# The first loads of a four-layer graph network on two queues, the first adjacency in chunks, and TensorE given products of a zero tile

## The diff under test

Adjacency 0 is loaded in four pieces, one for each chunk, with a semaphore each: chunks 0 and 1 on SyncE's queue, chunks 2 and 3 on ScalarE's. The second weight and the biases of layer 0 move to ScalarE's queue. The weights of layer 1 become loads of their own ahead of those of layers 2 to 6, and item 2 waits for them alone, item 4 for the others. GpSimd sets adjacency 0's diagonal chunk by chunk and tells VectorE of each; batch 1's power -1/2 now follows that in GpSimd's stream. On VectorE the rows of batch 1 move behind the masks of item 0's chunks 0 and 1, and a tile of zeros is written first. TensorE multiplies that tile three times at the start, and twice more once batch 0's variance is ready, before its first transposes; the results are not used.

```diff
--- before.py
+++ after.py
@@ -190,10 +190,13 @@
             return Y[0:P, c // 2, (c % 2) * (D + 1):(c % 2 + 1) * (D + 1)]
 
 
-        start_loaded, first_loaded, layers_loaded, consts_loaded = (
-            sem("start_loaded"), sem("first_loaded"), sem("layers_loaded"), sem("consts_loaded"))
+        start_loaded, first_loaded, next_loaded, layers_loaded, consts_loaded = (
+            sem("start_loaded"), sem("first_loaded"), sem("next_loaded"), sem("layers_loaded"),
+            sem("consts_loaded"))
         x_loaded = [sem(f"x_loaded{a}") for a in range(LANES)]
         adjT_loaded = [sem(f"adjT_loaded{a}") for a in range(LANES)]
+        chunk_loaded = [sem(f"chunk_loaded{c}") for c in range(C)]
+        chunk_set, warm_ready = sem("chunk_set"), sem("warm_ready")
         adjN_loaded = [sem(f"adjN_loaded{a}") for a in range(LANES)]
         adj3_loaded = [sem(f"adj3_loaded{i}") for i in range(4)]
         out_stored = [sem(f"out_stored{i}") for i in range(2)]
@@ -238,8 +241,11 @@
         start_loads = [(ident[:], t["ident"]), (bq[:], t["bq"]), (wqT[:, 0], t["wqT"][:, 0]),
                        (w0T[:, 0], t["w0T"][:, 0])]
         first_loads = [(w1T[:, 0], t["w1T"][:, 0]), (b0[:], t["b0"]), (b1[:], t["b1"])]
-        layer_loads = [(wqT[:, 1:], t["wqT"][:, 1:]), (w0T[:, 1:], t["w0T"][:, 1:]),
-                       (w1T[:, 1:], t["w1T"][:, 1:]),
+        next_loads = [(wqT[:, 1], t["wqT"][:, 1]), (w0T[:, 1], t["w0T"][:, 1]),
+                      (w1T[:, 1], t["w1T"][:, 1])]
+        next_value = 16 * len(next_loads)
+        layer_loads = [(wqT[:, 2:], t["wqT"][:, 2:]), (w0T[:, 2:], t["w0T"][:, 2:]),
+                       (w1T[:, 2:], t["w1T"][:, 2:]),
                        (wfT[:], t["wfT"]), (bf_rows[:], t["bf_rows"])]
         const_loads = [
             (adj25, t["adj25"]), (eye, t["eye"]), (gmask, t["gmask"]),
@@ -416,6 +422,8 @@
                 def q_product(n):
                     l, m = layer_of(n), batch_of(n)
                     if n == LANES:
+                        pe.wait_ge(next_loaded, next_value)
+                    if n == 2 * LANES:
                         pe.wait_ge(layers_loaded, layers_value)
                     if l == 0:
                         when_emptied(pe, ("xT", m))
@@ -769,6 +777,15 @@
                                      stop=True)
                         fills_bank(ins, ("wa",))
 
+                def warm_up(count):
+
+                    for i in range(count):
+                        mm(M[0:P, 0:N], E[0][:, 0:P], E[0][:], start=True, stop=True)
+
+                pe.wait_ge(warm_ready, 1)
+                warm_up(3)
+                pe.wait_ge(var_ready[LN_IN], 1)
+                warm_up(2)
                 pe.wait_ge(start_loaded, start_value)
                 input_transpose(0, "TR")
                 for p in range(PAIRS):
@@ -860,9 +877,14 @@
                     a, p = m % LANES, m // LANES
                     if p >= 2:
                         sp.wait_ge(S_ready, C * item(m - 2 * LANES, LAYERS - 1) + C)
-                    if p >= 1:
-                        sp.wait_ge(adjT_loaded[a], 16 * p)
+                    if m > LANES:
+                        sp.wait_ge(adjT_loaded[a], 16 * (p - (a == 0)))
                     sp.dma_start(adjT[a][p % 2][0:P], adjT_rows[m]).then_inc(adjT_loaded[a], 16)
+
+                def load_first_adjT(c):
+
+                    sp.dma_start(adjT[0][0][0:P, c, :], adjT_rows[0][:, c, :])\
+                        .then_inc(chunk_loaded[c], 16)
 
                 def load_adjN(m):
                     a, p = m % LANES, m // LANES
@@ -902,10 +924,11 @@
                 load_x(0)
                 for to, src in start_loads[2:]:
                     sp.dma_start(to, src).then_inc(start_loaded, 16)
-                load_adjT(0)
-                for to, src in first_loads:
-                    sp.dma_start(to, src).then_inc(first_loaded, 16)
+                for c in range(2):
+                    load_first_adjT(c)
                 load_adjT(1)
+                for to, src in next_loads:
+                    sp.dma_start(to, src).then_inc(next_loaded, 16)
                 for to, src in layer_loads:
                     sp.dma_start(to, src).then_inc(layers_loaded, 16)
                 for to, src in const_loads:
@@ -971,13 +994,19 @@
                 def set_diagonal(m):
 
                     a, p = m % LANES, m // LANES
-                    pool.wait_ge(adjT_loaded[a], 16 * (p + 1))
+                    if m:
+                        pool.wait_ge(adjT_loaded[a], 16 * (p + a))
                     for c in range(C):
+                        if m == 0:
+                            pool.wait_ge(chunk_loaded[c], 16)
                         rows = adjT[a][p % 2][0:P, c, chunk(c)]
                         ins = nc.gpsimd.affine_select(rows, rows, pattern=[[-1, P]],
                                                       compare_op=ALU.not_equal, fill=1.0, base=0,
                                                       channel_multiplier=1)
-                    ins.then_inc(diag_set, 1)
+                        if m == 0:
+                            ins.then_inc(chunk_set, 1)
+                    if m:
+                        ins.then_inc(diag_set, 1)
 
                 def inverse_std(s, m):
 
@@ -1085,9 +1114,9 @@
                         group_inverse()
 
                 inverse_std(LN_IN, 0)
+                set_diagonal(0)
                 inverse_std(LN_IN, 1)
-                for a in range(LANES):
-                    set_diagonal(a)
+                set_diagonal(1)
                 pool.wait_ge(layers_loaded, layers_value)
                 for a in range(LANES):
                     add_final_bias(a)
@@ -1122,6 +1151,11 @@
                 for to, src in start_loads[:2]:
                     act.dma_start(to, src).then_inc(start_loaded, 16)
                 act.dma_start(X[:, 1], x_rows[1]).then_inc(x_loaded[1], 16)
+                for c in range(2, C):
+                    act.dma_start(adjT[0][0][0:P, c, :], adjT_rows[0][:, c, :])\
+                        .then_inc(chunk_loaded[c], 16)
+                for to, src in first_loads:
+                    act.dma_start(to, src).then_inc(first_loaded, 16)
                 nc.scalar.preload_act_table(ACT.Sigmoid)
 
                 def q_out(n):
@@ -1550,8 +1584,10 @@
 
                 def mask(n, c):
                     m = batch_of(n)
-                    if layer_of(n) == 0 and c == 0:
-                        dve.wait_ge(diag_set, m + 1)
+                    if n == 0:
+                        dve.wait_ge(chunk_set, c + 1)
+                    elif layer_of(n) == 0 and c == 0:
+                        dve.wait_ge(diag_set, m)
                     dve.wait_ge(sig_ready, C * n + c + 1)
                     tt(S[:, c, :], S[:, c, :], adjT[m % LANES][m // LANES % 2][0:P, c, :],
                        ALU.mult).then_inc(S_ready, 1)
@@ -1858,6 +1894,8 @@
                         norm_columns(3)
                     mask(n, 0)
                     mask(n, 1)
+                    if n == 0:
+                        ln_rows(LN_IN, 1)
 
                     if p >= 4 and k in (1, 2, 3):
                         conv_out(r, (k - 1,))
@@ -1875,9 +1913,10 @@
                         attention_weights()
                         fusion_max()
 
-                for m in range(LANES):
-                    input_stats(m)
-                    ln_rows(LN_IN, m)
+                nc.vector.memset(E[0][:], 0.0).then_inc(warm_ready, 1)
+                input_stats(0)
+                ln_rows(LN_IN, 0)
+                input_stats(1)
                 for p in range(PAIRS):
                     for k in range(STEPS):
                         half(p, k)
```

## The program it belongs to

```python
# x: (16, 500, 128), adj: (16, 500, 500), f32
def layer0(x, adj, W_attn, b_attn, W0, b0, W1, b1, Wf, bf):
    adj = adj.at[:, idx, idx].set(1.0)
    for l in range(7):
        x0 = x
        q = x @ W_attn[l].T + b_attn[l]
        s = sigmoid(einsum('bid,bjd->bij', q, x))
        s = (s + 1e-5 * eye) * adj
        s = s / sum(s, axis=-1, keepdims=True)
        x = einsum('bij,bjd->bid', s, x)
        x = relu(x @ W0[l].T + b0[l])
        x = relu(x @ W1[l].T + b1[l]) + x0
    return x @ Wf.T + bf

for layer in (layer0, graph_attention, grouped_conv, relative_conv):
    h = maximum(layernorm(x), 0)          # layernorm over the 128 features
    x = x + layer(h)
```

## Baseline

| | |
|---|---|
| median of 3 runs | 1416.6 us (1416.39 to 1416.92) |
| the profiled execution | 1416.8 us, span 1414.9 us |
| TensorE matmul, weight load, VectorE, ScalarE, GpSimd | 98%, 73%, 66%, 59%, 12% of the span |
| chain of waits: TensorE, DMA, SyncE's queue | 93%, 1%, 1% |
| x of a batch, one adjacency | 250.0 KB, 976.6 KB |
| x of batch 0, of batch 1 at VectorE | 5.68 us, 12.19 us |
| transposes of batch 1 on TensorE | at 18.68 us, 0.59 us |
| first weights for item 2 and later: SyncE issues | 9.71 us to 18.62 us |

### One profiled run, no edit

The page is one execution under the profiler, slowest core; times in us unless marked ns, Lnnn a source line. Parts: engine busy times, 40 slices in busy tenths (PEclk is TensorE's granted clock), DMA queues, the critical chain, the costliest instruction groups (busy, mean ns, idle before and its releaser), DMA issues.

```text
span 1414.9 us, 22908 instructions
## 1 busy us (share of the span) xinstructions
PE 1384.6 (98%) x8508; PEld 1030.5 (73%) x8508; DVE 936.2 (66%) x2762; ACT 830.8 (59%) x1478; POOL 167.7 (12%) x212
## 2 busy tenths in 40 slices
PE   6999999999999999999999999999999999998998
PEld 4666767777777767777777777777777777776797
DVE  3666776667665876567766677665766567566774
ACT  3444457654676458664575646765467644677673
POOL 1011000010001110111111101111011110011122
PEclk9999999999999999999999999999999999999999
DMA  6300100020001210022000220002100111001031
GB/s 174 121 18 1 63 11 1 11 89 31 2 1 65 83 39 1 0 78 87 9 30 3 85 78 14 24 21 85 61 9 30 39 60 53 8 30 46 35 105 47
DMA packets 45128, 61.83 MB, mean 44 GB/s; under 512 B 2289, under 2 KB 44378, under 8 KB 45018
## 3 DMA queue, kind: packets, MB, share of 16 engines
q1 hardware_dynamic: 43715, 59.78, 12.2%
q10 hardware_dynamic: 1303, 0.58, 0.1%
HBM read 56.06 MB, written 4.10 MB: 43 GB/s over the span
## 4 chain that ended last, share of the span: by engine, by line
PE 93%; DVE 2%; ACT 2%; SPq 1%; DMA 1%; issue 1%
PE Y L455 27%; PE L L445 25%; PE M L472 8%; PE Z L434 7%; PE M L426 7%; PE L L513 4%; PE M L464 3%; PE L L633 3%; PE L L505 2%; PE L L521 1%; DMA bf_rows<-in_bf_rows 1%; PE L L487 1%; PE L L629 1%; PE L L601 1%; SPq L910 1%
## 5 line engine op out<-in xcount | busy, mean ns | idle before, releaser
L445 PE MATMUL L<-qT,xT 128*125 128x500 f32 x896 | 431.4, 583 | 0.0
L455 PEld LDWEIGHTS Y<-zaug,S 125*125 125x125 f32 x3584 | 408.5, 187 | 11.2 <-issue 11.1
L455 PE MATMUL Y<-zaug,S 125*125 125x129 f32 x3584 | 416.5, 273 | 0.0
L1556 DVE TENSOR_TENSOR S<-S,adjT 125x500 f32<-125x500 f32 x448 | 301.2, 690 | 121.1 <-ACT S L1140 111.4
L1140 ACT ACTIVATE S<-L 125x500 f32<-125x500 f32 x448 | 253.5, 587 | 45.9 <-PE L L445 45.8
L1563 DVE SCALAR_TENSOR_TENSOR ysum<-zaug,Y 125x258 f32<-125x258 f32 x224 | 95.0, 424 | 202.7 <-PE Y L455 202.2
L445 PEld LDWEIGHTS L<-qT,xT 128*125 128x125 f32 x896 | 150.2, 188 | 103.0 <-issue 85.7
L1147 ACT ACTIVATE tT<-M,b 128x500 f32<-128x500 f32 x112 | 75.8, 677 | 145.4 <-PE M L464 145.2
L1136 ACT ACTIVATE zaug<-Z 125x512 f32<-125x512 f32 x112 | 66.9, 597 | 152.8 <-PE Z L434 152.4
L987 POOL TENSOR_TENSOR rstd<-var_eps,neg_half 125x4 f32<-125x4 f32 (+1 forms) x66 | 71.8, 1088 | 669.9 <-DVE var_eps L1455 578.9
L434 PEld LDWEIGHTS Z<-w0T,xT 128*125 128x125 f32 x896 | 113.6, 189 | 36.1 <-issue 36.1
(11 more groups left out here) (250 smaller groups left out, 1391.7 us busy)
## 6 DMA issues: line engine op xcount, KB each, us to landing
adjT<-in_adjT SPq DMA_DIRECT2D x18, 976.6 KB
adjN<-in_adj SPq DMA_DIRECT2D x16, 976.6 KB
adj<-in_adjT SPq DMA_DIRECT2D x14, 976.6 KB
X<-in_x SPq DMA_DIRECT2D x15, 250.0 KB
out_x<-X SPq DMA_DIRECT2D x14, 250.0 KB
w1g<-in_w1g SPq DMA_DIRECT2D x1, 640.0 KB
w2g<-in_w2g SPq DMA_DIRECT2D x1, 640.0 KB
wqT<-in_wqT SPq DMA_DIRECT2D x1, 384.0 KB
```

Source lines behind the costliest of these rows:

```text
L445: mm(LOGIT[c], x_of(n)[:, chunk(c)], qT[:], start=True, stop=True)\
L455: ins = mm(y_out(ic), S[:, jc, chunk(ic)], zaug[a][:, jc, :], start=(jc == 0), stop=(jc == C - 1))
L1556: tt(S[:, c, :], S[:, c, :], adjT[m % LANES][m // LANES % 2][0:P, c, :], ALU.mult).then_inc(S_ready, 1)
```

## Forecast, written ahead of the run

TensorE was taken to bound the kernel, so a shift of the start reaches the end whole. 4.2 us lost at item 1 less 1.1 us at item 2 gave +3.1 us: 1419.7 us, range 1413.5 to 1423.5.

## Timing with the edit

Change in run time: +0.5%.

The kernel got slower: 1423.68 us (median of 6, 1422.61 to 1426.46) against 1416.78 us, a ratio of 1.005 with the interval 1.004 to 1.006, so 6.9 us more. The profiled execution took 1422.83 us with a span of 1421.0, 6.1 us more than before. From 100 to 400 us TensorE is busy for the same 298.82 us in both; the loss is made at the start.

What follows compares the result with a forecast made beforehand.

Steps and rivals of the forecast that it cites:

- when the last chunk lands: Adjacency 0's loads: from about 12.2 us both queues share 124 GB/s, 500 KB against as much, 8.1 us, so 20.3.
- the chain to item 1: From batch 1's reciprocal deviation behind the last diagonal to item 1's query product: 3.9 us, so 24.2 instead of 20.00.
- Item 2's wait for the weights: At item 2's query product: no longer waits for all layers' weights, 1.1 us back.
- the sum: Whole start: 4.2 us lost at item 1's query product, 1.1 us back at item 2, together +3.1 us.
- a TensorE turned slow by the longer gap: TensorE at the start: turning slow again in the longer gap would cost more; no size given.
- a second forecast: Landing of adjacency 0's last chunk: if at 17 us, little would change; no chance given.
- the products of zeros do not set the start: TensorE's start: slow products (2.03 us for two, later 1.11) move into waiting time; item 0's logits come earlier, no longer setting the start.

## Review

### Why the direction was right and the size wrong

The kernel got 6.9 us slower, from 1416.78 to 1423.68 us (ratio 1.005, 1.004 to 1.006); 3.1 us slower had been predicted, in a range that ended just below, at 1423.5. The forecast had the cause and the start of the chain right; it left out what the late start of item 1 cost on TensorE's clock and on VectorE.

**The main cause.** GpSimd's power -1/2 for batch 1, and with it batch 1's rows, transposes and first product, now stands behind the diagonals of all four chunks of adjacency 0, and the last chunk lands at 20.29 us, where the whole adjacency landed at 16.65. With that one line of order in GpSimd's stream put back, and all loads left as changed, the kernel took 1417.2 us (ratio 1.0, 0.9991 to 1.0009): the late chunk without the order costs nothing that can be measured. With the order alone, on GpSimd and VectorE, put into the old kernel it took 1419.68 us (ratio 1.0018, 1.0009 to 1.0028), 2.7 us more. With the changed kernel's order, but all four chunks on SyncE's queue, where the last landed at 16.86, it took 1420.59 us (ratio 1.0023, 1.0013 to 1.0032), 3.65 us more. So the late landing is worth some 3 of the 6.9 us, and only in the new order; the rest comes with the order when the chunk lands early too.

**Right: when the last chunk lands.** It had been argued that chunks 2 and 3, on ScalarE's queue behind batch 1's x, would share the 124 GB/s with adjacency 1 on SyncE's queue from 12.2 us on and land at 20.3. The last landed at 20.29: x was there at 12.04, the third chunk at 16.16, so each of the two took 4.1 us, an estimated 61 GB/s for 244.1 KB, half of the whole. With all four chunks on SyncE's queue ahead of adjacency 1 the last landed at 16.86, and from 12.2 to 16 us one queue then moved 125 GB/s where two had moved 123: the second queue brought nothing. The Trainium skill says the same in "DMA: Bandwidth & Descriptors", section "Issuing engines are not separate DMA queues": all issuers' transfers interleave on the same engines. Its section "Why a DMA increments its semaphore by 16 and not by 1" says that a transfer uses the largest number of engines up to 16 that divides the slowest dimension on both of its sides, which makes 5 for 125 rows; the DMA share of 0.33 fits 5 of 16 (0.31). That the landing was hit to the hundredth is luck, as it came between 19.17 and 23.57 us in four executions with these loads.

**Right: the chain to item 1.** Landing plus 3.9 us was predicted for item 1's query product, 24.2 us; it came at 24.60, the 0.4 us because the four transposes took 1.06 us at the slow clock instead of 0.59. Item 2's wait for the weights was to give 1.1 us back, because it now waits for layer 1's alone; the stretch in which the wait lay became 1.21 us shorter (3.86 to 2.65 us between item 0's second product and item 2's query product). The number is right, the reason was not put to use: all the weights were there at 31.12, long before item 2's query product at 37.76, and with the order alone, whose weights are not split, item 2 no longer waited for them either.

**Wrong: the sum stopped there.** The step that failed is the sum itself, 4.2 us for the later start of item 1 less 1.1 us for the weights. That a TensorE turned slow by the longer gap "would cost more" was said and given no price. The rows give one. TensorE had no work from 16.36 to 22.86 us, the granted clock fell from 1.00 to 0.50, and the stretch from item 1's query product to the next W0 product took 6.67 us instead of 4.49. In the profiled executions item 2's query product is late by 4.60 (start of item 1) + 2.18 (that stretch) + 0.62 (VectorE beside GpSimd, told below) - 1.21 (weights) = 6.19 us, from 31.57 to 37.76; 3.1 had been forecast. With the gap filled by six products of a zero tile the clock stayed at 1.00 and item 2's query product came 2.17 us earlier; the kernel took 1422.03 us (ratio 1.0032, 1.002 to 1.0045), which by the times alone is not clear of the 1423.68 us. The same gap in the sum made a second forecast wrong: with the last chunk at 17 us "little would change". With it at 16.86 us item 1's query product was only 0.73 us late, at 20.73, but TensorE fell to half clock all the same after a pause of 3.02 us, and the stretch to the next W0 product took 6.13 us instead of 4.49; the kernel was 3.65 us slower than the old one.

**Not seen at all: what the shift slides under.** GpSimd adds a bias to two batches as soon as the last of the weights has landed, at 31.1 to 31.9 us in every run, whatever the start does. Before, VectorE had next to nothing to do then. Shifted by some microseconds, its work falls under the adds and takes far longer: two normalisations 1.57 us instead of 0.48 in the changed kernel, where the stretch from that W0 product to item 0's second product grew by 0.62 us (3.84 instead of 3.22); two masks 3.26 instead of 1.27 with the order alone, 2.87 with the gap filled. It also held back part of what an early chunk gave: with the last chunk at 16.86 us the addition to `xT` took 1.55 us instead of 0.68. With GpSimd's order put back, item 1's masks were done 0.4 us into the adds and took no longer than usual (1.26 us for the last two). No run moved the adds away, so this rests on rows. The Trainium skill has it in "GPSIMD Engine Reference", section "1. Specifications": GpSimd shares its SBUF interfaces with VectorE, with contention where VectorE reads two SBUF inputs; the masks and the addition to `xT` do that, and the trace agrees for them; that the normalisations, which read one tensor and a number per row, are slowed too is a row of this trace whose reason no run here shows.

**Right as far as shown: the products of zeros do not set the start.** Item 0's query product went from 2.03 to 1.11 us, and its logits came earlier, into a wait for the adjacency. Alone on the old kernel they made no measurable difference (ratio 1.0005, 0.9995 to 1.0014): TensorE, done sooner, paused longer, in an execution in which batch 1's x was also 2 us late, and item 0's sums then started at the slow clock (4.91 us instead of 3.71), while item 2 still waited for weights until 31.57 us.

**What stays open.** Whether the products of zeros help within the changed kernel: without them the median was 1425.93 us (ratio 1.0059, 1.0045 to 1.0073), but its profiled execution also had the last chunk at 23.57 us. Why the landing of that chunk differs by up to 4.4 us between executions with the same loads (19.17 to 23.57 us) was not tested. Neither was how much of the 6.9 us the slow clock and the adds have each: their shares are read from rows of single executions.

### What to carry to other kernels

Cutting a load into pieces helps a consumer that takes them one by one; look at once for an engine whose in-order stream makes unrelated work stand behind the last piece. Here a second queue added no bandwidth, as both together moved no more than one (123 and 125 GB/s); it changed who waits, in favour of a transfer that was needed later. When a shift of the start is forecast, price also the clock that TensorE may lose in the gap, and look for work of another engine that starts at its own time, whatever the start does, and that the shifted work will meet.

### What the runs showed of the hardware

A TensorE that was fast early can be slow later: with the products of zeros alone on the old kernel it was at 0.50 from 20 to 23 us, in the first half of item 0's sums, after pauses of 1.42 and 0.68 us around a burst of 0.62 us, where the old kernel, which began slow and paused there for 0.72 us at most, ran the same sums at full speed. As batch 1's x was late in that execution too, the products are not shown to be the only cause of the pauses. A pause of 3.02 us with the same short work behind it also led to 0.50; in the runs with the order put back and with the gap filled the pauses from 10 to 40 us were at most 1.5 us and it stayed at 1.00. The length of one pause does not tell by itself: 1.50 us before item 2's query product left the clock at 1.00, with the order put back.

The column of the granted clock says 1.00 for the first microseconds of the kernel before too, though its query product of 2.03 us is as long as the one that runs at 0.50 in the kernel after (2.04 us). The first slow stretch of these executions is read from durations.

The collision of GpSimd and VectorE goes both ways: the two bias adds took 2.55 us in the kernel before, and 2.94 to 3.21 us where they ran beside masks or an addition of VectorE; beside the normalisations, in the changed kernel, they took 2.50 us.
